# Value rows spread by sixteen small transfers, x in two buffers, and three pieces of work issued earlier

**Profile.** One profiled execution on the slowest core, in us unless ns is written; L12 is line 12 of the kernel. 1 busy time (PEld: TensorE's weight loads), 2 busy tenths in 40 slices (PEclk: granted clock), 3 DMA queues, 4 the chain that ended last, 5 costly groups with the idle time before them and its releaser, 6 DMA issues.

```text
span 542.6 us, 16367 instructions
## 1 busy us (share of the span) xinstructions
PE 408.3 (75%) x7007; PEld 281.4 (52%) x7007; DVE 301.0 (55%) x688; ACT 273.2 (50%) x377; POOL 264.0 (49%) x285
## 2 busy tenths in 40 slices
PE   2446374978879777979778787878888877788886
PEld 1223242455646556555646555555646555466676
DVE  4457164845757374835766374836666375546422
ACT  2315032837285645737376536737276636356451
POOL 5517163543664285643763285624663476321314
PEclk9999565999899998899999989999889999699989
DMA  7652800190016400280018301380018100000000
GB/s 208 149 76 80 139 3 13 53 165 2 4 31 155 64 2 20 79 153 2 3 31 173 45 4 32 90 129 3 4 31 174 25 2 24 2 4 3 19 2 19
DMA packets 31313, 30.09 MB, mean 55 GB/s; under 512 B 2805, under 2 KB 26888, under 8 KB 31112
## 3 DMA queue, kind: packets, MB, share of 16 engines
q1 hardware_dynamic: 31240, 29.04, 25.9%
HBM read 4.52 MB, written 2.10 MB: 12 GB/s over the span
## 4 chain that ended last, share of the span: by engine, by line
PE 38%; DVE 15%; ACT 15%; issue 9%; POOL 9%; DMA 9%; SPq 5%; POOLq 0%; ACTq 0%; DVEq 0%
PE down L1124 8%; DMA q_stack<-maxT 7%; DVE neg_max L736 6%; POOL p_sum L484 6%; PE up L1112 6%; ACT xn L531 3%; SPq L366 3%; ACT L586 3%; ACT probs L586 3%; PE att L1046 2%; PE max L988 2%; PE max L996 2%; PE att L1063 2%; PE up L958 2%; PE down L1099 2%
## 5 line engine op out<-in xcount | busy, mean ns | idle before, releaser
L484 POOL TENSOR_TENSOR p_sum<-p_sum,probs 128x256 f32<-128x256 f32 (+2 forms) x120 | 107.9, 899 | 87.9 <-ACT probs L586 74.0
L736 DVE TENSOR_REDUCE neg_max<-max 128x4 f32<-128x1024 f32 (+3 forms) x93 | 97.2, 1045 | 48.5 <-PE max L996 48.4
L586 ACT ACTIVATE probs<-score 128x1024 f32<-128x1024 f32 (+1 forms) x80 | 75.1, 939 | 79.7 <-PE score L1029 79.3
L1124 PE MATMUL down<-w_sb,hidden 128*128 128x128 f32 x720 | 97.5, 292 | 3.2 <-ACT hidden L592 3.2
L1124 PEld LDWEIGHTS down<-w_sb,hidden 128*128 128x128 f32 x720 | 90.1, 203 | 12.5 <-ACT hidden L592 8.6
L592 ACT ACTIVATE hidden<-up,b_col 128x512 f32<-128x512 f32 x87 | 58.9, 687 | 58.0 <-PE up L1112 57.6
L469 POOL TENSOR_TENSOR acc<-acc,y_w 128x512 f32<-128x512 f32 x48 | 61.7, 1285 | 54.3 <-DVE y_w L845 54.3
L845 DVE TENSOR_TENSOR y_w<-down,combine 128x512 f32<-128x512 f32 x45 | 30.9, 686 | 79.8 <-PE down L1124 79.8
L484 POOL TENSOR_TENSOR p_sum<-probs 128x896 f32<-128x896 f32 x15 | 31.4, 2095 | 78.9 <-ACT probs L586 78.9
L1046 PE MATMUL att<-probs,v_diag 128*32 128x256 f32 (+7 forms) x1024 | 56.2, 309 | 10.7 <-ACT probs L586 9.6
L1046 PEld LDWEIGHTS att<-probs,v_diag 128*32 128x32 f32 x1024 | 31.0, 112 | 36.1 <-issue 16.5
(11 more groups left out here) (149 smaller groups left out, 649.1 us busy)
## 6 DMA issues: line engine op xcount, KB each, us to landing
v_diag<-v_tok SPq DMA_DIRECT2D x32, 256.0 KB, 6.9
q_stack<-q_parts SPq DMA_DIRECT2D x48, 128.0 KB, 2.4
k_stack<-k_parts SPq DMA_DIRECT2D x48, 128.0 KB, 2.4
xs<-L_attn_x SPq DMA_DIRECT2D x8, 256.0 KB, 7.9
layer_out<-acc SPq DMA_DIRECT2D x8, 256.0 KB, 2.3
q_stack<-q_stack SPq DMA_DIRECT2D x8, 128.0 KB, 2.8
w_f<-L_ffn_W SPq DMA_DIRECT2D x1, 768.0 KB
w_sb<-L_ffn_W SPq DMA_DIRECT2D x1, 768.0 KB
```

What stands on the lines that cost most here:

```text
L484: pool.tensor_tensor(total, sofar, new, ALU.add).then_inc(key_sums, 1)
L586: nc.scalar.activation(probs[:, u, :, 0:WIDTHS[u]], score_ps[:, :, 0:WIDTHS[u]], ACT.Exp, scale=SCALE).then_inc(exps, 1)
L736: nc.vector.tensor_reduce(neg_max[:, b * NQ + qt, :].rearrange("p (r m) -> p r m", r=NR)[:, :, m:m + n], banks[u % len(banks)][:, :, 0:n * ...
L1124: last = mm(banks[e % len(banks)][:, t * C:t * C + C], hidden[:, (e * CH + c) % HIDS, t * P:t * P + P], w2_sb[:, e * CH + c, :], start=(c ...
```

**Starting point.**

| what | value |
|---|---|
| time, median of 3 runs | 548.11 us (548.05 to 551.67) |
| profiled execution: time, span | 544.45 us, 542.6 us |
| mean granted clock of TensorE | 0.933 |
| busy: PE, DVE, ACT, POOL | 408.3, 301.0, 273.2, 264.0 us |
| chain that ended last: PE, DVE, ACT, issue, POOL, DMA | 38%, 15%, 15%, 9%, 9%, 9% |
| v_diag<-v_tok, 4 transfers for each pair, 256 KB each, issue to landing | median 6.9 us |
| q_stack<-q_parts, 128 KB each, issue to landing | median 2.4 us |
| xs<-L_attn_x, 256 KB each, issue to landing | median 7.9 us |
| one issue of a stack copy on SyncE (L366) | 0.61 us median |
| wait of DVE's statistics (L698) for x, whole run | 5.1 us in 2 waits, longest 3.8 |
| step of the pair around 237 us: last POOL key sum ends, DVE inverse (L780) starts | 262.28 us, 263.49 us |

**Computes.**

```python
x = x + attn(layernorm(x))     # q, k, v = x @ W_attn + b_attn, RoPE by head index, causal softmax, @ W_proj + b_proj
x = x + moe(layernorm(x))      # topk(x @ Wg + bg, 2), softmax of the two; all 6 experts in the kernel:
h = einsum('bsd,edh->ebsh', x, W1) + b1
y = einsum('ebsh,ehd->ebsd', gelu(h), W2) + b2
out = einsum('ebsd,bse->bsd', y, combine)
```

**Modification.** The values no longer go through a permuted copy of the normalised x. Before, ScalarE wrote `xnT_v` (permuted tokens), so that one transfer per i could fill 32 partitions of `v_diag`; now TensorE uses `xnT` as it is, and 16 transfers of 32 partitions each (four q times four i) do the same spread. x has two buffers, so ScalarE's copy `x_keep` is gone and GpSimd adds the bias to x directly. In each step SyncE issues the shift of sequence 1 ahead of the values of the next pair and of x of the pair after that. TensorE does the fourth lower product ahead of the second row sums. ScalarE normalises x2 ahead of the first exponential of the next pair.

```diff
@@ -165,8 +165,7 @@
         bg_col = sb("bg_col", [8, 1])
 
 
-        xs = sb("xs", [P, TT, C])
-        x_keep = sb("x_keep", [P, TT, C])
+        xs = [sb(f"xs{n}", [P, TT, C]) for n in range(2)]
         x_res = sb("x_res", [P, TT, C])
         stats = sb("stats", [P, TT, 6])
         moments = sb("moments", [P, TT, 2])
@@ -175,8 +174,6 @@
         center = sb("center", [P, TT])
         xn = sb("xn", [P, TT, C])
         xnT = sb("xnT", [P, TOK])
-
-        xnT_v = sb("xnT_v", [P, TOK])
         q_parts = sb("q_parts", [P, 3, TOK], BF16)
         k_parts = sb("k_parts", [P, 3, TOK], BF16)
         q_rest = sb("q_rest", [P, TOK])
@@ -245,8 +242,7 @@
         bias_cols = sem("bias_cols")
         w_split = sem("w_split")
 
-        x_loaded = sem("x_loaded")
-        x_kept = sem("x_kept")
+        x_loaded = [sem(f"x_loaded{n}") for n in range(2)]
         x_added = sem("x_added")
         x_stats = sem("x_stats")
         x_moments = sem("x_moments")
...
@@ -312,7 +307,7 @@
         GATE_STEPS = 9
         NSP, NVP, NMP, NKP = 2 * NSU, 2 * NVU, 2 * NMAX, 2 * NKS
 
-        STACK_IN, SHIFT_IN = 16 * (2 * TERMS + 1), 16 * NR
+        STACK_IN, SHIFT_IN, V_IN = 16 * (2 * TERMS + 1), 16 * NR, 16 * G * (P // KB)
         NC_DMA, NWA_DMA, NW_DMA = 1, 2, 9
         x_pairs = x.rearrange("(n s) (t p) c -> n p (s t) c", s=2, p=P)
         out_pairs = out.rearrange("(n s) (t p) c -> n p (s t) c", s=2, p=P)
@@ -337,9 +332,9 @@
         def _(sp):
             def load_x(p):
 
-                reuse(sp, xn_ready, p)
-                reuse(sp, x_kept, p)
-                sp.dma_start(xs[:, :, :], pair_of(x_pairs, p)).then_inc(x_loaded, 16)
+                reuse(sp, xn_ready, p - 1)
+                reuse(sp, x_added, p - 1)
+                sp.dma_start(xs[p % 2][:, :, :], pair_of(x_pairs, p)).then_inc(x_loaded[p % 2], 16)
 
             def row(v):
                 return v.rearrange("(a n) -> a n", a=1)
@@ -384,8 +379,9 @@
 
                 sp.wait_ge(v_ready, p + 1)
                 reuse(sp, pv, NVP * (p - 1))
-                for i in (0, 2, 1, 3):
-                    sp.dma_start(v_diag[p % 2][KB * i:KB * i + KB, :, :, :], v_tok[:, i, :, :]).then_inc(v_in, 16)
+                for q in range(P // KB):
+                    for i in (0, 2, 1, 3):
+                        sp.dma_start(v_diag[p % 2][KB * i:KB * i + KB, q, :, :], v_tok[KB * q:KB * q + KB, i, :, :]).then_inc(v_in, 16)
 
             def shift(p, b):
 
@@ -402,10 +398,11 @@
             def step(p):
                 if p + 1 < PAIRS:
                     front(p + 1)
+                shift(p, 1)
+                if p + 1 < PAIRS:
                     values(p + 1)
                 if p + 2 < PAIRS:
                     load_x(p + 2)
-                shift(p, 1)
                 if p + 1 < PAIRS:
                     shift(p + 1, 0)
                 if p:
@@ -455,9 +452,9 @@
 
             def residual(p):
 
-                pool.wait_ge(x_kept, p + 1)
+                pool.wait_ge(x_loaded[p % 2], 16 * (p // 2 + 1))
                 reuse(pool, x2_ready, p)
-                pool.tensor_tensor(x_res[:, :, :], x_keep[:, :, :], bp[:, None, :].to_broadcast([P, TT, C]), ALU.add).then_inc(x_added, 1)
+                pool.tensor_tensor(x_res[:, :, :], xs[p % 2][:, :, :], bp[:, None, :].to_broadcast([P, TT, C]), ALU.add).then_inc(x_added, 1)
 
             def add_expert(p, e):
 
@@ -532,9 +529,9 @@
                 return last
 
             def front_norm(p):
-                act.wait_ge(x_loaded, 16 * p + 16)
+                act.wait_ge(x_loaded[p % 2], 16 * (p // 2 + 1))
                 reuse(act, xnT_ps, p)
-                normalise(xn, xs, rstd, center, x_center, p).then_inc(xn_ready, 1)
+                normalise(xn, xs[p % 2], rstd, center, x_center, p).then_inc(xn_ready, 1)
 
             def second_norm(p):
                 act.wait_ge(x2_ready, p + 1)
@@ -545,19 +542,6 @@
                 act.wait_ge(xnT_ps, p + 1)
                 reuse(act, v_ps, p)
                 nc.scalar.activation(xnT[:, :], up_ps[0][:, :], ACT.Copy).then_inc(xnT_ready, 1)
-
-            def front_v(p):
-
-                reuse(act, v_ps, p)
-                act.wait_ge(xnT_ready, p + 1)
-                nc.scalar.activation(xnT_v[:, :].rearrange("c (t s q) -> c t q s", t=TT, s=KB),
-                                     xnT[:, :].rearrange("c (t q s) -> c t q s", t=TT, s=KB), ACT.Copy).then_inc(xv_ready, 1)
-
-            def keep_x(p):
-
-                act.wait_ge(x_loaded, 16 * p + 16)
-                reuse(act, x_added, p)
-                nc.scalar.activation(x_keep[:, :, :], xs[:, :, :], ACT.Copy).then_inc(x_kept, 1)
 
             def front_qk(p, n):
 
@@ -626,11 +610,8 @@
                 if more:
                     front_qk(p + 1, 0)
                     front_qk(p + 1, 1)
-                    front_v(p + 1)
                 if prev:
                     weight_rows(f)
-                if more:
-                    keep_x(p + 1)
                 if prev:
                     for n in range(4):
                         gelu(f, n)
@@ -650,9 +631,9 @@
                 if prev:
                     gelu(f, 10)
                     gelu(f, 11)
+                second_norm(p)
                 if more:
                     exp(p + 1, 0)
-                second_norm(p)
                 first_half(p)
                 if more:
                     exp(p + 1, 1)
@@ -664,8 +645,6 @@
             front_x(0)
             front_qk(0, 0)
             front_qk(0, 1)
-            front_v(0)
-            keep_x(0)
             act.wait_ge(bias_ps, 2)
             nc.scalar.activation(b1_col[:, :], att[:, 8:8 + NCH], ACT.Copy).then_inc(bias_cols, 1)
             nc.scalar.activation(bg_col[:, :], att[0:8, 32:33], ACT.Copy).then_inc(bias_cols, 1)
@@ -704,8 +683,8 @@
                 last.then_inc(mom_sem, 1)
 
             def front_stats(p):
-                dve.wait_ge(x_loaded, 16 * p + 16)
-                layernorm_stats(xs, stats, x_stats, moments, x_moments, p)
+                dve.wait_ge(x_loaded[p % 2], 16 * (p // 2 + 1))
+                layernorm_stats(xs[p % 2], stats, x_stats, moments, x_moments, p)
 
             def front_qk(p, n):
 
@@ -721,7 +700,7 @@
             def front_v(p):
 
                 dve.wait_ge(v_ps, p + 1)
-                reuse(dve, v_in, 16 * G * p)
+                reuse(dve, v_in, V_IN * p)
                 by_head = v_tok[:, :, :, :].rearrange("p n t c -> p (n t c)")
                 out = bass.AP(tensor=by_head.tensor, offset=by_head.offset, ap=[by_head.ap[0], (TT * C + D, G), (KB, TT * G), (1, D)])
                 nc.vector.tensor_tensor(out, up_ps[1][:, :].rearrange("p (a i d) -> p i a d", i=G, d=D),
@@ -963,9 +942,8 @@
 
             def front_v(p):
                 pe.wait_ge(qk_rest, 2 * p + 1)
-                pe.wait_ge(xv_ready, p + 1)
                 for t in range(TT):
-                    last = mm(up_ps[1][:, t * C:t * C + C], xnT_v[:, t * P:t * P + P], wa[:, 2 * C:3 * C], start=True, stop=True)
+                    last = mm(up_ps[1][:, t * C:t * C + C], xnT[:, t * P:t * P + P], wa[:, 2 * C:3 * C], start=True, stop=True)
                 last.then_inc(v_ps, 1)
 
             def maxima(p, b, lo, hi, banks=(max_ps,)):
@@ -1037,7 +1015,7 @@
                 b, u = divmod(k, NVU)
                 pe.wait_ge(exps, NSP * p + NSU * b + u + 1)
                 if u == 0:
-                    pe.wait_ge(v_in, 16 * G * (p + 1))
+                    pe.wait_ge(v_in, V_IN * (p + 1))
 
                     pe.wait_ge(y_ready, 2 * p + 1) if b else reuse(pe, xl_ready, p)
                 for j, off, gg in SCORE_UNITS[u]:
@@ -1205,9 +1183,9 @@
                 if more:
                     maxima(p + 1, 0, 5, NMAX)
 
+                if prev:
+                    lower(f, 3)
                 row_sums(p, 1)
-                if prev:
-                    lower(f, 3)
                 if more:
                     max_rows(p + 1, 0)
                 project(p)
```

More of the change, by code:

```diff
@@ L258, in layer_program @@
         xnT_ready = sem("xnT_ready")
-        xv_ready = sem("xv_ready")
         q_ps = sem("q_ps")
@@ L1206, in step @@
                     maxima(p + 1, 0, 5, NMAX)
-                row_sums(p, 1)
                 if prev:
                     lower(f, 3)
+                row_sums(p, 1)
                 if more:
```

**Forecast.** A chain passing between engines, not one busy engine, was taken to set the time. Gains of 4 us in the first step, about 1.4 in each of six and 2.5 in the last gave 534.5 us, range 525 to 545.

**After the run.** New time over old: 1.0171, so slower.

The change makes the kernel slower: 555.98 us median (554.63 to 561.96, 5 runs) against 548.11 us (547.13 to 552.85, 5 runs), a ratio of 1.0171 with a 95% interval of 1.0123 to 1.022. The profiled execution took 558.87 us with a span of 557.1 us, 14.5 us above the span of before. The two profiled executions lie at opposite ends of their kernels' runs (544.45 us is the shortest of the kernel before that is on record, 558.87 us one of the longer ones after), so their spans differ by more than the medians do. The forecast was 534.5 us.

A forecast was written before the change was run, and what follows sets the result against it.

The forecast's parts named there:

- The shift's gain: Sequence-1 shift issued earlier on SyncE: second scores 6 us earlier in first step, at most 1.64 us in steady ones.
- The stall for x: DVE waits 2 to 3 us for x behind 16 value issues, giving back nearly all of 1.64 us in six steps.
- The moved lower product: Fourth lower product on TensorE ahead of second row sums: hides up to 0.7 us where GpSimd's sums are last.
- The earlier normalisation: Second normalisation on ScalarE starts 2.2 us earlier, ahead of table load and exponential; about 0.6 us remain as gain.
- The value product without the permuted copy: Front part: the value product's 0.34 us wait goes; without the permuted and x copies about 0.4 us gained.
- The strongest way to end slower: Small 32-partition transfers land late, x 5 us late, DVE's maxima and next shift slip 3 to 4 us: about 555 us.

**Why the prediction was wrong.**

**The cause.** The kernel became slower, 555.98 us against 548.11, mainly because the load of x for the pair after next now stands behind 16 issues of the values in SyncE's queue, 0.6 us each; DVE's waits for x grew from 5.1 to 35.4 us, and TensorE's for DVE's maxima behind it from 11.7 to 38.3 us. With x issued ahead of the values, and nothing else changed, the kernel took 533.25 us, 22.7 us less. The second cause is the lower product ahead of the row sums: with it put back alone the kernel took 549.14 us (6.8 less), with both undone 524.21 us. The kernel before, with only the new order of the issues and its four value transfers, took 526.14 us, 23.6 us less than the kernel before beside it (549.74 us; 17.0 us less by the spans of the profiled executions). The late x and the moved product took all of that gain and 6 to 8 us more.

**The shift's gain: right in kind, a little small in size.** The shift is the transfer of the row maxima ahead of which the scores can't start. The prediction gave its earlier issue 6 us in the first step and 1.64 us in each other, TensorE's idle time ahead of the scores in one step. The first step did gain 5.8 us at the first inverse of DVE (68.89 to 63.07 us). In the kernel before, TensorE waited for that transfer 1.99, 1.60, 1.64, 2.53 and 2.07 us in the next five steps; with only the order of the issues changed, the time from the maxima to the second inverse fell in them by 2.1, 1.7, 1.7, 2.6 and 2.2 us, to 24.9 us. So the wait was the right bound for its own step, and the step that was read has one of the shortest.

**The stall for x: seen, but capped at the wrong place.** This is the first of two steps that failed. The prediction had x leave at 249 us, 11.5 us after the shift, and stall DVE for 2 to 3 us per step, giving back "nearly all" of the shift's 1.64 us, and 2 us in the first step: 10 to 12 us in all, an estimate from its own terms. With the product in its old place, a late x cost 24.9 us (549.14 against 524.21 us). The trace has x leaving 12.35 us after the shift's issue (306.74 to 319.09) and landing so that DVE waits 3.4 to 3.9 us in each of five steps and 8.83 us in the first. In that first step, with the product back, the second inverse came 7.6 us later than with x first too (84.92 against 77.32 us), where the prediction took off 2 us; in the changed kernel the first residual came at 90.06 instead of 87.85 us, so nothing of the 5.8 us was left. In the steady steps the stall isn't capped by the gain. The maxima behind the statistics wait, TensorE stands 3.62 us at its next maxima product, its granted clock is 0.50 (1.2 GHz) in the four microseconds after, and from the statistics to the second inverse it took 12.0 us (323.41 to 335.39) where it took 11.2 before (252.33 to 263.49). From maxT to that inverse the steps got 1.8 to 3.9 us longer (29.3 to 30.5 us against 26.6 to 27.5) in five steps, of which 1.5 to 2.1 us are the moved product's: with that put back they are 27.5 to 28.4 us, 2.4 to 3.5 us above the 24.9 to 25.1 us with x first as well. The sum also counted six such steps besides the first; there are five.

**The moved lower product: the wrong sign.** This is the second step that failed. The prediction gave it up to 0.7 us per step, hiding it where GpSimd's sums come last. But the product had been hidden already, behind DVE's inverse of 1.76 us. Moved up, it left TensorE idle for 1.5 to 2.3 us at the projection (16.3 us in 8 waits, 2.8 in 4 before). When DVE was late it also held back the row sums by 0.98 us. And the clock fell at another place: in the kernel with x first, the next lower product, which feeds ScalarE, took 3.21 us at a granted clock of 0.60, against 1.95 us with the product put back, and ScalarE's second normalisation started 1.15 us later than its input allowed (POOL's last operation ended at 318.09, ScalarE was in the gelus to 319.3). With the product put back the clock fell as well in that step, but over the fourth lower product (3.46 us), partly beside DVE's inverse. How much of the cost is the order and how much the place of the slow clock wasn't separated. In the runs the moved product costs 6.8 us with x late and 9.0 us with x in time.

**The earlier normalisation: right where nothing else delays ScalarE.** Forecast 0.6 us; from the residual to `x_h` it is 7.82 us after the change (277.65 to 285.47) and 8.48 before (266.94 to 275.42), 0.66 us less in that step and in two others. In the three other steps between the first and the last it is 8.3 to 9.2 us after the change; with the product put back it is 7.8 us in all six. **The value product without the permuted copy: no gain.** Forecast 0.4 us; from `xnT` to DVE's `v_tok` it is 6.35 us in both kernels. DVE has a maximum of 0.94 us to take just ahead of `v_tok`:

```profile
297.53 0.94 DVE L715 TENSOR_REDUCE neg_max<-max 128x4 f32<-128x768 f32 x1
298.40 0.67 DVE L706 TENSOR_TENSOR v_tok<-up,bv_t 128x512 f32<-128x512 f32 x1
```

so products that are ready sooner find DVE busy. The 10.8 us of work that ScalarE lost are hardly seen in the time either: the kernel with everything of the change but the late x and the moved product took 524.21 us, and the kernel before with only the order of the issues changed 526.14 us; the lead of the former is there at the first residual (81.70 against 86.08 us) and didn't grow after it (485.54 against 488.45 us at the last).

**The strongest way to end slower** put x 5 us late and the time at 555 us. What happens behind a late x was right (DVE's maxima slip), but its reason wasn't, and the nearness of 555 to 555.98 us is luck, as 6.8 us of the measured time are the moved product's, which it left out. The small transfers don't land late: they land in 2.0 us, where the large ones took 6.9; it is their issues that hold x back. The Trainium skill, DMA: Bandwidth & Descriptors, section Anatomy of one DMA — SWDGE (gpsimd) path, puts the fixed cost of a transfer at about 2 us, mostly the wait for the write's receipt. It states that for the GpSimd path; the 2.0 us of the 64 KB transfers from SyncE agree. The same table gives the sequencer's dispatch some 50 ns; SyncE's issues here took 0.59 to 0.61 us each, and for a plan of issues the measured figure decides.

Still open: how much of the 25 us that a late x costs with the product put back (549.14 against 524.21 us) is the stall itself and how much the lower clock behind it. They weren't separated. That the clock alone is the cause is ruled out: with x first the kernel took 526.9 to 534.68 us at mean granted clocks of 0.903 to 0.921, and the kernel before, timed beside it, 545.2 to 552.98 us at 0.891 to 0.928. Open too is why the order of the issues alone gave 23.6 us by the medians and 17.0 us by the profiled spans; the shorter times from the maxima to the second inverse add up to 14.3 us of it.

**What to carry to other kernels.**

Splitting one transfer into many moved cost from the DMA engines (25.9% of their time in that queue's packets before, 19.6% after) to the queue that issues them: count the issues (0.6 us each here) ahead of every later transfer of that queue, and put the one with the nearest reader first. When a late input stalls an engine that works in fixed order, look for who stands behind it in turn, and at what clock TensorE runs after its idle time, before calling the stall paid by a gain elsewhere. Read a wait in every step and not in one, as it was 1.60 to 2.53 us here from step to step. Work that already fills another engine's latency (a product during DVE's inverse) isn't free to move.

**What the runs showed of the hardware.**

- TensorE's clock fell around idle times of 1.7 to 3.6 us within a busy stretch: it was 0.60 over 3.3 us behind 1.74 us of idleness, and 0.50 over 4 us behind 3.62 us. A 16-matmul group of 128x128 took 3.21 us in the first and 1.95 us at full clock. Not every such idle time was followed by a fall: in the kernel before with only the order of the issues changed, TensorE was idle for 2.0 us ahead of the row sums in six steps, and over the 3 us behind it the granted clock was 0.50 in three of them (137.5, 253.7 and 369.7 us) and 1.00 in the three others (196.0, 312.1 and 428.1 us). The Trainium skill, TensorE: Matmul & The Clock Gate, section Part 1: The HAM clock gate, has two levels only, 1.2 and 2.4 GHz; the windows agree, with 0.50 and 1.00 in whole stretches and mixed values where a change falls inside.
- The time of an issue on SyncE didn't go by the bytes: 0.77 us for the 12 KB of row maxima, 0.59 us for 64 KB pieces of values, 0.61 us for 128 KB stack copies and for the 256 KB value transfers of before, 0.53 us for the 256 KB of x (medians). So 16 pieces took 10.57 us where 4 transfers with the same bytes took 2.58.
- A DVE operation on 128x32 elements took 1.20 us instead of 0.19 us while GpSimd added `acc` (both lines are from the kernel with x first, where the same operation took 0.19 us in 10 of 16 times):

```profile
309.16 1.27 POOL L466 TENSOR_TENSOR acc<-acc,y_w 128x512 f32<-128x512 f32 x1
309.27 1.20 DVE L732 TENSOR_TENSOR max_parts<-max_rest,max_parts 128x32 bf16<-128x32 f32 x1
```

The DVE operation ends as GpSimd's does, and the inverse starts only then (310.40 us). In the kernel before it took 1.21 us at the same place, ahead of the inverse at 263.49 us. It fits what the Trainium skill, SBUF — State Buffer, section SBUF: two separate sides, says of the pair of ports that DVE's operations with two SBUF inputs share with GpSimd: whoever starts first holds it for the whole instruction.
